# Three rounds of slots in place of two in the expert tail of an attention and mixture-of-experts kernel

**Profiler page.** The page is one execution under the profiler, slowest core; times in us unless marked ns, Lnnn a source line. Parts: engine busy times, 40 slices in busy tenths (PEclk is TensorE's granted clock), DMA queues, the critical chain, the costliest instruction groups (busy, mean ns, idle before and its releaser), DMA issues.

```text
span 1111.2 us, 18975 instructions
## 1 busy us (share of the span) xinstructions
PE 1037.6 (93%) x6037; PEld 571.2 (51%) x6037; DVE 715.0 (64%) x1295; ACT 603.3 (54%) x955; POOL 706.2 (64%) x507
## 2 busy tenths in 40 slices
PE   2699999999999999999999999999999999897795
PEld 1354554554555455455545554555554544367784
DVE  2466666666766676666766666767666877267564
ACT  3255555566457645665456646655556445545453
POOL 6246666666577755785578568765766577645464
PEclk9799999999999999999999999999999999998898
DMA  3222222222233223222332133222322241276772
GB/s 118 52 49 59 59 58 69 68 50 60 58 96 102 59 69 90 66 59 51 76 87 53 48 78 88 60 59 59 92 56 58 51 121 43 84 215 166 215 213 84
DMA packets 80103, 91.59 MB, mean 82 GB/s; under 512 B 36086, under 2 KB 55290, under 8 KB 80008
## 3 DMA queue, kind: packets, MB, share of 16 engines
q1 hardware_dynamic: 76712, 81.91, 29.4%
q0 software_dynamic: 3296, 8.46, 2.0%
HBM read 44.56 MB, written 12.67 MB: 52 GB/s over the span
## 4 chain that ended last, share of the span: by engine, by line
PE 72%; POOL 6%; ACT 5%; issue 5%; SPq 4%; DVE 3%; DMA 3%; POOLq 0%; DVEq 0%; ACTq 0%
PE bank L1216 18%; PE st_ps L1199 8%; PE bank L1240 5%; PE bank L1231 5%; PE mx_ps L1176 5%; PE st_ps L1205 4%; PE st_ps L1201 4%; PE st_ps L1203 4%; PE bank L1142 2%; PE bank L1144 2%; PE bank L1143 2%; POOL rows L603 2%; PE bank L1168 2%; PE bank L1188 2%; ACT probs L729 2%
## 5 line engine op out<-in xcount | busy, mean ns | idle before, releaser
L924 DVE TENSOR_REDUCE mxp<-mx_ps 128x2 f32<-128x1024 f32 x256 | 313.0, 1223 | 265.5 <-PE mx_ps L1176 264.4
L563 POOL TENSOR_TENSOR psums<-probs 128x1024 f32<-128x1024 f32 x128 | 307.3, 2401 | 201.5 <-PE bank L1231 171.6
L729 ACT ACTIVATE probs<-st_ps 128x1024 f32<-128x1024 f32 x256 | 261.9, 1023 | 281.5 <-PE st_ps L1205 281.3
L1216 PE MATMUL bank<-probs,vals 128*64 128x512 f32 x1024 | 247.9, 605 | 0.0
L558 POOL TENSOR_TENSOR qk<-rope_c,rope_w 128x1024 f32<-128x1024 f32 x64 | 152.2, 2379 | 26.5 <-DMA rope_w<-rope_s 26.3
L1199 PE MATMUL st_ps<-qk_hi,qk_lo 64*128 64x512 f32 x512 | 128.2, 497 | 8.8 <-ACT probs L729 8.7
L1199 PEld LDWEIGHTS st_ps<-qk_hi,qk_lo 64*128 64x128 f32 x512 | 47.8, 183 | 150.1 <-issue 135.3
L570 POOL TENSOR_TENSOR onorm<-osb,rden 128x512 f32<-128x512 f32 x63 | 83.3, 1322 | 59.5 <-PE bank L1240 59.5
L1216 PEld LDWEIGHTS bank<-probs,vals 128*64 128x64 f32 x1024 | 62.0, 136 | 110.6 <-issue 105.8
L911 DVE TENSOR_TENSOR rope_s<-bank,cs 128x512 f32<-128x512 f32 x128 | 87.7, 686 | 42.0 <-PE bank L1144 42.0
L1176 PE MATMUL mx_ps<-qk_hi 64*128 64x512 f32 x512 | 105.3, 405 | 8.9 <-DVE mxp L924 5.5
(11 more groups left out here) (172 smaller groups left out, 1454.7 us busy)
## 6 DMA issues: line engine op xcount, KB each, us to landing
rope_w<-rope_s SPq DMA_DIRECT2D x256, 128.0 KB, 2.4
rden<-rden_row SPq DMA_DIRECT2D x126, 128.0 KB, 2.9
vals<-in_w1x SPq DMA_DIRECT2D x39, 259.0 KB, 3.1
rows_in<-rows SPq DMA_DIRECT2D x39, 194.0 KB, 3.0
rows<-fill SPq DMA_DIRECT2D x15, 194.0 KB, 2.6
xraw<-in_x SPq DMA_DIRECT2D x8, 256.0 KB, 3.0
xq<-in_x SPq DMA_DIRECT2D x8, 256.0 KB, 3.0
w2s<-in_w2t SPq DMA_DIRECT2D x8, 256.0 KB, 3.3
```

The source lines that it names most:

```text
L563: g.tensor_tensor(psums[:, half, :, :], probs[:, n % 2, 2 * half, :, :], probs[:, n % 2, 2 * half + 1, :, :], ALU.add).then_inc(pool_sum, 1)
L729: a.activation(probs[:, n % 2, kt, :, :], st_ps[:, :, :], ACT.Exp, scale=SCALE).then_inc(exp_done, 1)
L924: v.tensor_reduce(mxp[:, j % 2, qt, 0:P:DH], mx_ps[:, :, :], AX.X, ALU.max).then_inc(max_read, 1)
L1216: ins = t_.matmul(o_ps[halves(h), :], vals[:, b % 2, kt, c0:c0 + DH], probs[:, n % 2, kt, h, :], start=(kt == 0), stop=(kt == KT - 1))
```

**Timings so far.**

- time, median of 3 runs: 1110.72 us (1110.08 to 1111.98)
- profiled execution, its own time: 1112.89 us
- span of the profile: 1111.2 us
- busy share of TensorE, VectorE, ScalarE, GpSimd: 93%, 64%, 54%, 64%
- TensorE busy in 1026 to 1044 us: 9.81 of 18.00 us
- TensorE busy in 1044 to 1092 us: 44.41 of 48.00 us

**Task.**

```python
x = x + _layernorm(_L0_attn_ref(_layernorm(x), ...))       # 16 heads of 64
x = x + _layernorm(_L0_ffn_ref(_layernorm(x), ...))
# in _L0_ffn_ref, for every token:
aff = x @ centroids.T
assign = jnp.argmax(aff, axis=1)                           # one of 8 experts
alpha = jax.nn.sigmoid(aff[assign])
h = jax.nn.relu(_layernorm(x, ln_g[e], ln_b[e]) @ w1[e].T + b1[e])
y = x + h @ w2[e].T + b2[e]
out = alpha * y + (1 - alpha) * x
```

**Patch.** The first seven batches' whole tiles become a round of their own, slots 17 to 20, and the last round holds slots 21 to 38. The number of slots stays at 39. The new round's table is made in six parts between slot steps on VectorE; in the steps during attention only the first round's table is made, as before.

```diff
-ROUNDS = ((6, 17), (B, TILES + E - 1))
+ROUNDS = ((6, 17), (7, 21), (B, TILES + E - 1))
...
-        if b1 < B and b1 * NP + 9 <= n < b1 * NP + 15:
+        if b1 < B - 1 and b1 * NP + 9 <= n < b1 * NP + 15:
...
             place(B - 2)
-            for t in range(0, 3):
-                step(t)
+            step(0)
+            step(1)
+            table(1, 0)
+            table(1, 1)
+            step(2)
             stats_a(B - 1)
             step(3)
...
                                    op0=ALU.mult, op1=ALU.mult).then_inc(l_norm, 1)
+            table(1, 2)
             step(4)
...
             step(6)
+            table(1, 3)
             step(7)
+            table(1, 4)
             step(8)
+            table(1, 5)
             choose(B - 1)
```

**Effect.** New time over old: 1.0036, so close to no change.

| | before | after |
|---|---|---|
| time, median of 6 runs each | 1111.35 us (1109.83 to 1113.8) | 1116.08 us (1115.04 to 1118.45) |
| ratio, with its 95% interval | | 1.0036 (1.0023 to 1.005) |
| profiled execution, span | 1111.2 us | 1114.8 us |
| its own time | 1112.89 us | 1116.5 us |

The change makes the kernel slower by 4.0 us (0.36% of 1111.35; by the interval of the ratio 2.6 to 5.6 us). The medians differ by 4.7 us, the spans of the two traces by 3.6 us.

What follows compares the result with a forecast made beforehand. SyncE's queue, issuing both loads and fill writes, was taken to set the tail's pace. Slot 18's wait of 6.3 us plus 0.5 for the table less 1.3 gave 5.5 us, so 1116.2 us, range 1110.8 to 1119.0.

Steps and rivals of the forecast that it cites:

- The hole moves and is not filled: SyncE's queue in the tail: slots 17 to 20 go ahead of the fill writes; issuing stays 11.05 us and 22 times 2.29 us.
- The wait for slot 10's store: SyncE's queue at slot 18: its rows wait for slot 10's store and start at 1036.0, not 1029.7; 6.3 us lost.
- GpSimd's scatter as the reason for that wait: GpSimd's queue: it has just scattered the last batch, so it issues slot 10's store only at 1030.72.
- The table: VectorE: second table of some 18 operations of about 0.17 us, most falling into idle time; counted as 0.5 us.
- 1.3 given back: Sum's deduction of 1.3 us; the text names about 1 us, from a store that lands sooner.
- The other side: SyncE's queue: stores land in time, store waits after slot 21, at most 2 us, vanish: 1108.5 us; faster by over 0.2%: 0.10.

**Why the prediction was right.**

**The main cause.** The third round buys nothing, because the four slots (steps of 128 rows of one expert) that it puts ahead of the hole (TensorE's idle time while SyncE's queue issues eight writes of fill rows) are loaded by the same queue that issues those writes. And it costs 4.0 us, most of them because slots 18 and 19 now reach a row buffer, one of eight, before the result of its last user is stored. With row buffers of their own for slots 17 to 20 the changed kernel takes 1.000 times the time of before (0.9989 to 1.001), in place of 1.0036, and the kernel before with the same buffers 0.9994 (0.9982 to 1.0005). Each ratio is to the kernel before, timed beside the kernel in question. The difference between the two kernels falls from 0.0036 to 0.0006, so some 0.0030 of 1111 us, or 3.3 us, are waits for stores; by the intervals of the three ratios that figure is uncertain by some 2 us (an estimate). The queue's own waits for stores fell by 3.2 us with these buffers, from 4.2 to 1.0 us. The new table alone, put into the kernel before, costs 1.3 us (ratio 1.0012, 1.000 to 1.0023).

**The hole moves and is not filled: right.** The prediction held that SyncE's queue, not the last batch's table or scatter, makes TensorE idle, and that four slots ahead of the eight fill writes would leave it idle as long. In neither kernel does the queue wait for the table or for a scatter in the tail. TensorE idles 9.66 us in front of slot 21 after, 7.29 us in front of slot 17 before: the hole did not stay as long but grew. TensorE already waited 0.51 to 0.73 us for the rows of each of the slots 18 to 20, so it went into the hole with hardly any work in hand. With the fill writes done twice the hole is 20.70 us and the kernel 12.4 us slower than after (10.9 us by the traces), with the four slots still ahead of them. And with the waits for stores taken away by extra row buffers, the third round still gains nothing: ratio 1.000 against 0.9994.

**The wait for slot 10's store: right, and somewhat too large.** The prediction let slot 18's load wait for slot 10's store, which frees its buffer, and had the rows leave at 1036.0 us, 6.3 us late, with the one store time that it had read, 5.31 us. They left at 1034.77, about 3.0 us late, since this store took at most 2.9 us, although its issue came at 1031.86 instead of 1030.72. The 5.31 us was a slow store: the landings that the trace of before times have a median of 3.2 us (2.2 to 3.9, that one not among them). The four slots took 4.3 us more than their issuing needs, of which 3.5 us were for stores; the other 0.8 us, for a weight buffer, was not in the sum. Slot 21 came at 1052.97 where 1053.9 was forecast.

**GpSimd's scatter as the reason for that wait: half shown.** The store does stand behind four scatters on GpSimd, and with the scatter moved behind four more stores it left 3.8 us sooner. But the kernel kept a ratio of 1.0033 (1.002 to 1.0045): slot 18 started only 1.4 us sooner, as this store took 5.3 us. A new wait of 1.7 us came up at slot 27, so that the waits for stores went only from 4.2 to 3.5 us. The order on GpSimd alone did not remove the waits; four more buffers did. Why one store takes 2.9 us and another 5.3 us stays open.

**The table: undersized.** 0.5 us was counted, on the view that VectorE's idle time takes the rest. The trace has slot 16's weights 1.1 us late, and the kernel before with the table added takes 1.3 us more. The 18 operations took 4.4 us of VectorE in all, not 18 times 0.17, and 1.1 us of them came through to the queue. The time from slot 4's rows to slot 16's weights bears that out in every trace: 40.6 and 41.0 us in the two kernels without the table (before, with and without extra row buffers), 41.9 to 42.1 us in the five with it. That it comes through along the last batch's norm and routing, which VectorE works on between the same steps, is the likely path and was not tested.

**The sum.** 5.5 us was forecast: 6.3 for slot 18's wait, 0.5 for the table, 1.3 given back (its text accounts for about 1 of the 1.3). 4.0 us was measured by the ratio, and 3.6 us by the traces: 5.3 us at slot 21, less 1.7 us regained behind the hole. So the wait at slot 18 was counted at twice its size (3.0 us), the table at less than half, and 0.5 us of waiting at slot 19 and 0.8 us at slot 17's weights not at all; that these errors partly cancel is luck. Luck too is how close the predicted 1116.2 us lies to the measured 1116.08: it was added to 1110.72 us, and the kernel before, taken again beside the changed one, came at 1111.35.

**The other side** of the forecast had the stores land in time and the waits for stores behind slot 21, at most 2 us, go away, for 1108.5 us. The stores ahead of the hole did not land in time, and one wait behind it stayed: slot 28's rows follow a store of 4.15 us and wait 0.9 us for it. The 2 us is right only by chance: 52.5 us hold 21 and a half slots, not 22, which leaves about 3.3 us for waits of every kind; those for stores in the kernel before are 2.1 us.

**What to carry to other kernels.**

Before work is moved into a gap, ask what the gap is made of: if one queue issues both the work and what causes the gap, their order does not shorten it; less issuing, or issuing elsewhere, might, and neither was tried here. Then look at which waits the gap had been hiding: a buffer of a ring is free only after the step that frees it, here a store of 3 to 5 us, and a gap gives that step time which a reordering takes away. A few more buffers for the moved pieces, given to both kernels, tell such a wait from the rest.

**What the runs showed of the hardware.**

The stores to the output, all of 128 rows by an indirect DMA, took from 2.9 us at most (slot 10's in the kernel after) to 5.31 us (slot 19's in the kernel before) from issue to landing in the same stage; 3.25, 4.15 and 5.01 us stand in the chains of waits too. Issuing slot 10's store 3.8 us sooner let the load behind it go only 1.4 us sooner; what makes one slower than another is open.

On SyncE's queue of the kernel after, the eight fill writes, each at an address read from memory, start 1.17 us apart (the first at 1042.14, the last at 1050.30), and the last one, in the chain in front of slot 21, took 1.94 us from issue to landing. So issuing them one after another was 8.2 of the 10.83 us. The Trainium skill, "DMA: Bandwidth & Descriptors", section "Issuing engines are not separate DMA queues", says that the sequencer's time to start a DMA is usually small beside the DMA itself. Here the trace does not agree: a write's turn on the queue, with the reading of its address, is more than half of its time from issue to landing.
